# Scores of the next attention ahead of the router's work on TensorE, and other slots for the block products

**Profile.** How to read it: one execution, slowest core, us unless ns; L and a number is a source line. 1 busy time by engine, 2 the same in 40 slices (tenths; PEclk the granted TensorE clock), 3 DMA queues, 4 the chain that set the end, 5 groups by cost and what they waited for, 6 DMA issues and landing times.

```text
span 408.2 us, 13738 instructions
## 1 busy us (share of the span) xinstructions
PE 387.3 (95%) x5312; PEld 334.0 (82%) x5312; DVE 302.3 (74%) x814; ACT 218.1 (53%) x692; POOL 130.4 (32%) x262
## 2 busy tenths in 40 slices
PE   4899999999999999999999999999999999997985
PEld 3778888888887888878887888888888879886974
DVE  7166788787688678868788687878678778777572
ACT  1244565664556555556555664565555665563442
POOL 1133243232433214442423232434224242322332
PEclk9999999999999999999999999999999999996899
DMA  8523322102230123020222102110111101111011
GB/s 277 202 55 96 111 75 60 27 12 55 67 101 9 27 52 68 18 66 12 56 75 55 26 13 63 30 25 16 17 17 29 26 17 17 28 24 19 19 29 35
DMA packets 49338, 20.68 MB, mean 51 GB/s; under 512 B 41262, under 2 KB 45713, under 8 KB 49274
## 3 DMA queue, kind: packets, MB, share of 16 engines
q1 hardware_dynamic: 45242, 9.64, 11.5%
q10 hardware_dynamic: 4032, 10.16, 7.9%
HBM read 12.57 MB, written 2.41 MB: 37 GB/s over the span
## 4 chain that ended last, share of the span: by engine, by line
PE 84%; DVE 8%; issue 3%; ACT 2%; DMA 2%; POOL 1%; ACTq 0%; POOLq 0%; DVEq 0%
PE ps L463 11%; PE ps L535 9%; PE ps L562 9%; PE ps L573 6%; PE ps L547 6%; PE ps L584 5%; PE ps L512 4%; PE ps L514 4%; PE ps L516 4%; PE ps L585 3%; PE ps L492 3%; PE ps L605 2%; PE ps L498 2%; PE ps L496 2%; PE ps L595 2%
## 5 line engine op out<-in xcount | busy, mean ns | idle before, releaser
L776 ACT COPY pt<-ps 113x339 f32<-113x339 f32 x128 | 50.4, 445 | 47.8 <-PE ps L562 47.2
L885 DVE TENSOR_REDUCE mx<-ps 113x12 f32<-113x588 f32 x64 | 49.1, 767 | 35.7 <-PE ps L535 35.7
L911 DVE TENSOR_REDUCE psum<-probs 113x12 f32<-113x588 f32 x64 | 48.4, 756 | 27.0 <-ACT probs L762 26.8
L418 POOL TENSOR_SCALAR shift<-mv,rstd 128x1 f32<-128x1 f32 (+1 forms) x50 | 20.1, 401 | 149.8 <-ACT rstd L811 149.8
L463 PE MATMUL ps<-tokw,xs 128*128 128x192 f32 (+1 forms) x300 | 56.6, 340 | 5.2 <-DMA tokw<-in_tokw 4.3
L463 PEld LDWEIGHTS ps<-tokw,xs 128*128 128x128 f32 (+1 forms) x300 | 49.4, 193 | 9.0 <-DMA xs<-in_x 5.3
L407 POOL TENSOR_SCALAR kbd<-k,const 64x294 f32<-64x294 f32 x64 | 34.2, 544 | 64.9 <-ACT q L755 64.9
L562 PE MATMUL ps<-const,probs 113*113 113x113 f32 x384 | 50.3, 268 | 4.5 <-DVE probs L920 4.4
L562 PEld LDWEIGHTS ps<-const,probs 113*113 113x113 f32 x384 | 45.0, 180 | 8.7 <-issue 8.2
L920 DVE TENSOR_TENSOR probs<-probs,rsum 113x588 f32<-113x588 f32 x64 | 50.0, 781 | 2.2
L892 DVE TENSOR_TENSOR probs<-ps,mx 113x588 f32<-113x588 f32 x64 | 49.4, 772 | 2.2
(11 more groups left out here) (93 smaller groups left out, 803.8 us busy)
## 6 DMA issues: line engine op xcount, KB each, us to landing
xs<-in_x ACTq DMA_DIRECT2D x24, 384.0 KB, 3.7
vbd<-vrow SPq DMA_DIRECT2D x160, 18.4 KB
out<-o SPq DMA_DIRECT2D x24, 96.0 KB, 1.6
tokw<-in_tokw ACTq DMA_DIRECT2D x3, 192.0 KB, 3.5
w<-in_w SPq DMA_DIRECT2D x1, 472.5 KB, 4.3
xs<-in_x SPq DMA_DIRECT2D x3, 128.0 KB, 3.3
add<-in_add SPq DMA_DIRECT2D x1, 361.5 KB, 7.9
p<-in_p SPq DMA_DIRECT2D x2, 145.5 KB
```

Source lines behind the costliest of these rows:

```text
L776: nc.scalar.copy(pt[n % 2][:, 3 * half:3 * half + 3, :].rearrange("p g i -> p (g i)"), ps[0:PP, 2 + half, 0:3 * PP]).then_inc(pt_ready[hal ...
L885: nc.vector.tensor_reduce(mx[:].rearrange("p (b h) -> p b h", b=2), score_view, AX.X, ALU.max).then_inc(mx_ready, 1)
L911: nc.vector.tensor_reduce(psum[:].rearrange("p (b h) -> p b h", b=2), probs_view(n), AX.X, ALU.add).then_inc(sum_ready, 1)
```

**Starting point.**

| what | value |
|---|---|
| median of 3 runs | 409.84 us (408.98 to 411.83) |
| time of the profiled execution | 410.03 us |
| its span | 408.2 us |
| TensorE matmul busy | 387.3 us (95%) |
| VectorE busy | 302.3 us (74%) |
| ScalarE busy | 218.1 us (53%) |
| GpSimd busy | 130.4 us (32%) |
| chain that ended last: TensorE | 84% |
| chain that ended last: VectorE | 8% |

**Reference program.**

```
h = patches(x) @ W.T                                   # 3136 tokens x 192
h = layernorm(h + attention1(h))                       # 12 heads of 16, causal, plus q . rel_emb
# second layer: q, k, v from a router with two of eight LoRA experts of rank 16
p = softmax(h @ Wg.T + bg);  combine = top-2 weights of p, 0 elsewhere
hw = (h @ A + ba) * combine
qkv = h @ Wqkv.T + bqkv + 2 * (hw @ Bm + combine @ bb)
h = layernorm(h + attention2(qkv) @ Wproj.T + bproj)   # 12 heads, no mask
```

**Change tried.** TensorE's scores of tile n+1 move from the start of slot n+1 to the end of slot n, ahead of the transposes of `hw` and the router's product; they come after these where the tile needs keys and queries of the block that is projected in slot n (`fresh`). The router's list (`ROUTED`) is one slot later for most blocks of the middle. The work per slot from which the lists of `EMBED`, `QKV1` and `QKV2` are made counts differently, and so these lists change. In the slots up to 0 an embedding is split into two halves of three products, around the transposes of the block before (`split`), and ScalarE copies in that order. The second input block is loaded by SyncE's queue behind the first, no longer by ScalarE's. The lists that come out of it, for the blocks 19 to 24, whose work lies in the last slots:

```diff
--- before.py
+++ after.py
@@ -70,6 +70,12 @@
 CHAINS += [(2, j) for j in range(TILES - LEAD, TILES)]
 SLOT1 = [CHAINS.index((1, t)) for t in range(TILES)]
 SLOT2 = [CHAINS.index((2, t)) for t in range(TILES)]
+TAIL = SLOT1[-1] + 1
+
+
+def attention_of(n):
+
+    return CHAINS[n][0] if n < TAIL else 0
 
 
 def by_slot(slots):
@@ -85,12 +91,16 @@
 SLOTS = max(DONE2) + 3
 
 
+ROUTED = [n + 4 + (n > LEAD and attention_of(n + 5) == 2) for n in DONE1]
+
+
+
 WORK = {n: 0.0 for n in range(-9, SLOTS)}
 for n in range(len(CHAINS)):
-    WORK[n] += 4
+    WORK[n] += 4 - 21
     WORK[n + 1] += 7
 for b in range(BLOCKS):
-    for n, work in ((DONE1[b] + 2, 4), (DONE1[b] + 3, 5), (DONE1[b] + 4, 2), (DONE2[b] + 2, 4)):
+    for n, work in ((DONE1[b] + 2, 4 - 6), (DONE1[b] + 3, 5), (ROUTED[b], 2 - 11), (DONE2[b] + 2, 4 - 6)):
         WORK[n] += work
 
 
@@ -98,8 +108,8 @@
 
 EMBED = [max(FIRST, n - 3) for n in START]
 QKV1 = [max(FIRST + 1, n - 2) for n in START]
-QKV2 = [max(DONE1[b] + 5, SLOT2[first_use(b)] - 2) for b in range(BLOCKS)]
-for slots, work in ((EMBED, 13), (QKV1, 11), (QKV2, 19)):
+QKV2 = [max(ROUTED[b] + 1, SLOT2[first_use(b)] - 2) for b in range(BLOCKS)]
+for slots, work in ((EMBED, 13), (QKV1, 14 - 3), (QKV2, 19)):
     for n in slots:
         WORK[n] += work
 
@@ -125,14 +135,14 @@
 
 for _ in range(8):
     spread(EMBED, 13, lambda b: (max(FIRST, START[b] - 8), max(FIRST, QKV1[b] - 1)))
-    spread(QKV1, 11, lambda b: (max(FIRST + 1, START[b] - 5, EMBED[b] + 1), max(FIRST + 1, START[b] - 2)))
-    spread(QKV2, 19, lambda b: (DONE1[b] + 5, max(DONE1[b] + 5, SLOT2[first_use(b)] - 2)))
+    spread(QKV1, 14 - 3, lambda b: (max(FIRST + 1, START[b] - 5, EMBED[b] + 1), max(FIRST + 1, START[b] - 2)))
+    spread(QKV2, 19, lambda b: (ROUTED[b] + 1, max(ROUTED[b] + 1, SLOT2[first_use(b)] - 2 + (SLOT2[first_use(b)] > len(CHAINS) - 6))))
 
 embeds = by_slot(EMBED)
 turns = by_slot(QKV1)
 out1 = by_slot([n + 2 for n in DONE1])
 turns1 = by_slot([n + 3 for n in DONE1])
-routers = by_slot([n + 4 for n in DONE1])
+routers = by_slot(ROUTED)
 qkv2s = by_slot(QKV2)
 
 OUT2 = [n + 2 + (n + 2 in [m + 2 for m in DONE1]) for n in DONE2]
@@ -334,6 +344,7 @@
         def _(sp):
             for u in range(3):
                 sp.dma_start(xs[:, 0, 2 * u:2 * u + 2], x[0, :, 2 * u:2 * u + 2]).then_inc(x0_loaded[u], 16)
+            sp.dma_start(xs[:, 1], x[1]).then_inc(x_loaded[1], 16)
             sp.dma_start(w1a[:], w1a_in).then_inc(w1a_loaded, 16)
             sp.dma_start(w1b[:], w1b_in).then_inc(w1b_loaded, 16)
             sp.dma_start(add1[:], add1_in).then_inc(add1_loaded, 16)
@@ -450,19 +461,20 @@
 
         @block.tensor
         def _(pe):
-            def embed(b, bank, free):
+            def embed(b, bank, free, pieces=range(KX)):
                 k = tokens(b)
                 if free:
                     pe.wait_ge(*free)
                 if b > 0:
                     pe.wait_ge(x_loaded[b % XS], 16 * ((b - 1) // XS + 1 if b % XS == 0 else b // XS + 1))
-                for m in range(KX):
+                for m in pieces:
                     if b == 0 and m % 2 == 0:
                         pe.wait_ge(x0_loaded[m // 2], 16)
                         pe.wait_ge(tokw_loaded[m // 2], 16)
                     last = nc.tensor.matmul(ps[0:k, bank, 0:E], xs[:, b % XS, m, 0:k], tokw[:, m, :],
                                             start=(m == 0), stop=(m == KX - 1))
-                last.then_inc(emb_done, 1)
+                if m == KX - 1:
+                    last.then_inc(emb_done, 1)
                 return h_ready, b + 1
 
             def transpose_h(b, free):
@@ -629,12 +641,7 @@
             bank3 = bank4 = bank5 = bank6 = None
 
             for n in range(FIRST, SLOTS):
-                layer, t = attention(n)
                 before, u = attention(n - 1)
-                if layer == 1:
-                    scores(L1, t, n)
-                if layer == 2:
-                    scores(L2, t, n)
                 for b in out1(n):
                     if b == 0:
                         pe.wait_ge(p1_loaded, 16)
@@ -648,14 +655,16 @@
                         if n > LAST:
                             keep_busy(2)
                         bank6 = out_project(L2, p2, b, SLOT2, bank6)
-                if n < 0:
+
+                split = bool(n <= 0 and turns(n))
+                if split:
                     for b in embeds(n):
-                        if embed_bank(n) == 5:
-                            bank5 = embed(b, 5, bank5)
-                        else:
-                            bank6 = embed(b, 6, bank6)
+                        embed(b, 6, bank6, range(KX // 2))
                 for b in turns(n):
                     bank5 = transpose_h(b, bank5)
+                if split:
+                    for b in embeds(n):
+                        bank6 = embed(b, 6, None, range(KX // 2, KX))
                 if before:
                     if n == 1:
                         pe.wait_ge(zeros_ready, 2)
@@ -684,7 +693,7 @@
                         pe.wait_ge(w1a_loaded, 16)
                         pe.wait_ge(w1b_loaded, 16)
                     bank4 = bank5 = project_qkv1(b, bank4, bank5)
-                if n >= 0:
+                if not split:
                     for b in embeds(n):
                         if embed_bank(n) == 5:
                             bank5 = embed(b, 5, bank5)
@@ -701,12 +710,19 @@
                         if n > LAST:
                             keep_busy(2)
                         bank6 = out_project(L2, p2, b, SLOT2, bank6)
+
+                layer, t = attention(n + 1)
+                fresh = bool(layer == 2 and block_of(t) in qkv2s(n))
+                if layer and not fresh:
+                    scores(L1 if layer == 1 else L2, t, n + 1)
                 for b in routers(n):
                     bank3 = transpose_hw(b)
                 for b in turns1(n):
                     if b == 0:
                         pe.wait_ge(lora_loaded, 16)
                     route(b)
+                if fresh:
+                    scores(L2, t, n + 1)
 
         @block.scalar
         def _(act):
@@ -718,7 +734,7 @@
             def load_x(b):
                 act.dma_start(xs[:, b % XS], x[b]).then_inc(x_loaded[b % XS], 16)
 
-            for b in range(1, XS):
+            for b in range(2, XS):
                 load_x(b)
 
             def take_h(b, bank):
@@ -816,11 +832,11 @@
                 before, u = attention(n - 1)
                 for b in routers(n):
                     router_exp(b)
-                if n < 0:
-                    for b in embeds(n):
-                        take_h(b, embed_bank(n))
                 for b in turns(n):
                     take_ht(b)
+                if n <= 0 and turns(n):
+                    for b in embeds(n):
+                        take_h(b, 6)
                 if before:
                     take_pt(n - 1)
                 for b in turns1(n):
@@ -838,7 +854,7 @@
                         take_q2(b)
                 for b in turns(n):
                     take_v(L1, b, NB, SLOT1)
-                if n >= 0:
+                if not (n <= 0 and turns(n)):
                     for b in embeds(n):
                         take_h(b, embed_bank(n))
                 if before:
```

**Predicted.** The prediction took TensorE to bound the kernel, only its waits and slow stretch being winnable: 409.8 - 2.5 - 1.5 - 5.4 = about 400.5 us, about 405 with the slow stretch kept; it put 401.5, range 397.5 to 407.5.

**Outcome.** Run time went down by 3.2%.

The changed kernel takes 397.14 us (median of 4 runs, 395.62 to 397.46); the kernel before, in the same runs, 409.41 us. The ratio is 0.968, 95% interval 0.964 to 0.973. The profiled execution took 395.62 us with a span of 393.8 us, 14.4 us less than the span before; it is the fastest of the four, so the spans differ by 2 us more than the medians.

A forecast was written before the change was run, and what follows sets the result against it.

The forecast's parts named there:

- The tail: Last slots: 1.9 us wait and 4.5 us half clock go, 1 us comes back; 5.4 us off if the clock holds.
- TensorE's wait for the router's `hw`: Tail: one 1.9 us wait should go, with the projection early and 3 us of products ahead of the `hw` transposes.
- the half clock behind it: Tail: granted clock half for 9 us after that wait, costing about 4.5 us; probably goes with the wait.
- new waits: Tail: next scores need keys made in the same slot, and the slot before has less to do; 1 us back.
- The start: Start: half an embedding fills the 1.4 us features wait, an earlier load serves the second block's 1.0; 1.5 us off.
- The middle: Middle: TensorE's products nearly gapless, their work unchanged; only waits of probabilities' transposes for VectorE shrink, 2.5 us off.
- an earlier softmax: Scores ahead of the router's work start the softmax earlier; with moved block products, 2.5 of 4.4 us waits go.
- The prediction's rival: Tail: thinner slots bring longer key waits, half clock lasts over twice the stretch; about 415 us; slower by over 1%: 0.05.

**Why the prediction was right in its direction and fell short in its size.**

The prediction forecast a gain of 8 us (401.5, range 397.5 to 407.5); 12.3 us were measured, and 397.14 lies just below the range. By the two profiled spans the gain is 14.4 us: 8.2 in the middle (from the first scores to the last scores of layer 1), 4.1 in the tail behind it, 2.1 in the start. The main cause is in the middle, and the prediction had put it at nothing: TensorE takes less time for the same products where fewer of them stand next to products that use another part of its array, 7.0 of the 8.2 us by their neighbours in the trace. The prediction's three terms:

**The tail: near in size, by the clock alone, and in part by luck.** The prediction took 1.9 us off for TensorE's wait for the router's `hw`, 4.5 for the half clock behind it, and put 1 us on for new waits. Measured: 4.1 us off by the profiles (59.0 to 55.0 from the last scores of layer 1 to the last output projection). The wait is gone, but waits for keys take 2.6 us in place of 0.2, so TensorE's marked waits in the tail are 4.3 us after 4.0 before. What was gained is the clock: the granted clock was half from 370.4 to 380.6 us before, about 5.1 us by estimate, and is 1.00 all through the tail after. At full clock the tail before would have taken 53.9 us by the same estimate, 1.1 less than the changed one. That the wait for `hw` went comes from the lists: with only the scores moved it is still 1.3 us, and with the new lists and the old order it is gone (tail 54.4 us, no half clock). That the clock held is not secure. With one product of one column more in 43 slots of the middle, ahead of the weighed values, the tail has the same program and the same waits, but the granted clock was half for 6.8 us of it (most of them in this stretch, 0.52 in the mean), and it took 58.3 us:

```profile
370.00:375.00 5.00, 5.00 (x29) 4.86 (x21) 4.09 (x14) 1.96 (x6) 0.62 (x3) 0.52 0.14 22
```

Two of the four executions of the changed kernel had a mean granted clock of 0.994 (0.999 the others), so the medians need not hold the whole of these 5.1 us.

**The start: right, a little small.** 1.5 us forecast, 2.1 measured to the first scores; the waits for the transposed features (1.4 us) and for the second input block (1.0) are gone, and 0.7 us for a weight came.

**The middle: the step that failed.** The prediction took the middle for a sum of waits and took 2.5 us off for an earlier softmax. It held the rest of TensorE's time for fixed, "not its work, which stays the same". Measured: 8.2 us (323.6 to 315.4), with the marked waits nearly unchanged (5.4 to 5.2 us): the transposes of the probabilities wait 1.8 us less, and other waits 1.6 more. What fell is the time of the same products where they stand beside others of another kind. Scores, mask and weighed values use a part of TensorE's array, the router's and the output's products nearly the whole of it. Before, many slots ran weighed values (part), router (whole), scores (part), output projection (whole); now weighed values and scores stand together, and the router's work and the output projection too. A product next to such a change takes 0.1 us longer: the first output product 0.43 us behind scores and 0.32 behind the router's product; the router's second product 0.33 ahead of the mask and 0.24 ahead of the output. The changes went from 190 to 110, and the router's and output's groups take 7.4 us less in the middle; counted by their neighbours, at 0.1 us each, 7.0. An added product of one column measured the price by itself: in 43 slots, between weighed values and scores, the kernel took 408.5 us, and ahead of the weighed values 404.9. Where it stood there behind a product on the whole array, in 28 of the 43 slots, it took 0.21 us instead of 0.31, and the product ahead of it 0.1 less as well.

The Trainium skill, page "TensorEngine Tiling (Array Packing)", Tiling Modes, Key Properties, says that going to another tiling mode drains TensorE, and gives no duration. The trace agrees with about 0.1 us at most changes between part and whole, and shows none between weighed values (113*32) and scores (32*49); that the cause is such a drain was not shown by a run.

**The order is not what makes the gain by itself.** With only the scores moved ahead, the kernel took 408.1 us against 408.9 before (interval of the ratio 0.995 to 1.002). Without its marked waits the middle was 4.5 us shorter, and VectorE gave it back as waits: its slot opens with the router's maximum, which now waited for a product issued after the scores (26.9 us in 22 waits, 11.4 in 16 before), so TensorE's transposes waited 8.4 us for the softmax instead of 4.4. The line of the change that decides is the router's list: its second half one slot later. With the scores moved and the router late, all block lists as before, the kernel took 400.6 us (0.976 of the time before) and its middle 316.3, against 315.4 in the changed kernel. The late router does two things. VectorE no longer waits for the product ahead of the softmax (7.7 us in 6 waits). And the transposes of `hw` of one block fall into the slot of the next block's product, 15 times in the middle instead of 4. With the scores moved this second effect is small: the changes are 110 with it or without, and by the neighbours 0.4 us fall away. With the scores where they were, it takes the changes from 190 to 168, about 2.1 us by the neighbours: with the new lists, the late router among them, and the old order, the middle is 318.2 and the time 398.3 us. So the order adds 2.8 us in the middle on top of the lists, and the intervals of the two times overlap.

**The block lists** give little in the middle, 0.9 us (316.3 to 315.4). In the tail they took away the wait for `hw`. The prediction's rival was longer waits in thinner tail slots and twice the half clock. The longer waits did come (2.6 us for keys); the half clock did not in the profiled execution.

What stays open: the late router with old lists and old order was not run, so the shares of the late router and of the new lists in the 5.4 us that come without the order are not separated. Of these 5.4 us, 0.9 are marked waits, 3.1 lie in the router's and output's groups (2.1 of them by the neighbours), and 1.4 in other groups, without a cause that a run separates. Why the clock held in the changed tail and fell in the same tail of another run stays open too. Putting the router ahead of the weighed values made new waits of 8.3 us for `hw` and 417.8 us in all, and says nothing on the price of a change.

**What to carry to other kernels.**

On an engine that looks full, add up the distance from each start to the next by what stands before and behind, not only the waits: the same group at 0.24 and at 0.33 us is a cost that no idle time shows. Where such a price shows, keep products on a part of TensorE's array together, and those on the whole array together; count neighbours, since in this kernel not every change cost. And look whether a gain in granted clock comes again in other runs of the same program before it is called the change's. When the order of one engine changes, look at what the other engine's program takes first in the slot: a gain of several us was given back nearly in full by one small maximum that stood ahead of the softmax, and came when it was put one slot later.

**What had not been expected of the hardware.**

A change between products on a part of the array and on the whole costs about 0.1 us on either side of the whole one in most places: `hw`'s two transposes take 0.22 us to the next start ahead of the output projection, and 0.32 ahead of scores. Entering through them is free in the trace (scores to transposes to output, without the 0.1); through the router's first product it is not (0.34 us behind the weighed values and 0.24 behind the transposes). Their first weights are 9 columns wide and the router's 128; whether that is the reason, no run shows. The last products of layer 1's q, k and v, on 64 rows, count as a part too: an embedding takes 2.15 us behind them and 2.05 behind other products, both ahead of weighed values. Between weighed values and scores, both on parts of the array but of different shape, no price was seen: weighed values take 0.48 us to the next start whichever comes behind, and mask and scores cost nothing more behind them. Timeline rows of TensorE, before, where the transposes stand ahead of scores:

```profile
221.27 0.28 PE L613 MATMUL ps<-const,comb 128*9 128x128 f32 x1
221.38 0.27 PE L614 MATMUL ps<-const,hw 128*128 128x128 f32 x1
221.59 0.72 PE L535 MATMUL ps<-kbd,q 32*49 32x98 f32 x24
```

and after, ahead of the output projection:

```profile
333.66 0.28 PE L625 MATMUL ps<-const,comb 128*9 128x128 f32 x1
333.77 0.27 PE L626 MATMUL ps<-const,hw 128*128 128x128 f32 x1
333.88 0.49 PE L596 MATMUL ps<-p,yt 96*128 96x192 f32 x2
```
